# Sixteen experts' weights kept in on-chip memory from before the expert stage

### Which function is being tuned?

```python
x = x + L0_xattn(layernorm(x), ctx)            # 16 heads
x = x + L0_ffn(layernorm(x))                   # y = sum_e C[n,e] * (W[e] @ x[n]), twice, gelu between
x = x + L1_xattn(layernorm(x), ctx)            # 16 heads, no projections
x = x + L1_ffn(layernorm(x))                   # below

# L1_ffn: per sequence, 64 experts, top 8, hidden size 192
probs = softmax(x @ router_w.T); w, ids = top_k(probs, 8)
h = silu(xb @ w_gate[e]) * (xb @ w_up[e])      # xb: the rows that go to expert e
y = h @ w_down[e]
out = segment_sum(y * w, token) + shared(x)
```

### What was edited?

The weights of experts 0, 4, 8, ..., 60 are copied from the inputs to a buffer in DRAM, one expert per sequence from sequence 8 to 23, right behind a load of the context. In the last sequence's part of the order they are loaded from there into the memory of the mixtures' weights: three experts ahead of the last context load, four behind the first of the last two halves' max rows, nine behind the second's. The ring of five serves the other 48 experts. ScalarE gets one Silu on two numbers ahead of the first expert.

```diff
--- before.py
+++ after.py
@@ -73,6 +73,7 @@
 }
 SCATTER = tuple(177.209 + 2.5 * i for i in range(16))
 LAST = {2: {"d_swap": 178.6, "d_down": 180}, 1: {"d_up": 160, "d_swap": 166, "d_down": 168}}
+KEEP = (104, 104.1, 104.2) + (112.7,) * 4 + (123,) * 9
 LAST_SCATTER = {3: (166, 1.6), 2: (164.2, 1), 1: (164.2, 0.1)}
 W_MIX = tuple(10 * s + 1 + 2 * k for s in range(4) for k in range(3))
 
@@ -100,6 +101,7 @@
                     at = table[kind, h]
                     for i, p in enumerate(at):
                         placed.append((SUBS * b + HALF[kind][h] + p, (what, *job, i) if len(at) > 1 else (what, *job)))
+    placed += [(SUBS * (NB - 1) + p, ("keep", i)) for i, p in enumerate(KEEP)]
     placed.sort(key=lambda v: v[0])
     yield from (piece for _, piece in placed)
     for e in range(NE + 2):
@@ -250,6 +252,7 @@
         empty_rows = row[0][:, 0, :]
 
         NW, NX, NY, NID = 5, 8, 6, 8
+        KEPT, EVERY = len(KEEP), NE // len(KEEP)
         WGU = 2 * DT * FH
         gate_flat = [exps_flat[:, i * WGU:(i + 1) * WGU] for i in range(3)]
         gate_flat += [t[:, :, :, :].rearrange("p i t n -> p (i t n)")[:, 0:WGU] for t in (row_mem, x_mem[:, NY // 2:NXB])]
@@ -257,6 +260,10 @@
         down_flat = [exps_flat[:, 3 * WGU + i * 2 * D:3 * WGU + (i + 1) * 2 * D] for i in range(3)]
         down_flat += [ctx_o[:, :, :].rearrange("p t d -> p (t d)"), v_x[0][:, :, :, :].rearrange("p t h r -> p (t h r)")]
         down_mem = [t[0:FC, 0:2 * D].rearrange("p (a d) -> p a d", a=2) for t in down_flat]
+        kept = [t[:, :, :, :].rearrange("p l a d -> p (l a d)").bitcast(F32)[:, i * (WGU + 2 * D):(i + 1) * (WGU + 2 * D)]
+                for w in wmix for t in w for i in range(KEPT // 4)]
+        kept_gu = [t[:, 0:WGU].rearrange("p (u a f) -> p u a f", u=2, a=DT) for t in kept]
+        kept_down = [t[0:FC, WGU:].rearrange("p (a d) -> p a d", a=2) for t in kept]
         erow = [t[:, :, :].rearrange("p n s -> p (n s)")[:, i * ROW:(i + 1) * ROW].bitcast(F32)
                 for t in q_st for i in range(3)][0:NX]
         eid = [sidx[0][:, 0, i:i + 1] for i in range(NID)]
@@ -272,6 +279,8 @@
 
         gates = misc[:, :].rearrange("p (t n) -> p t n", t=TILES)[:, :, NE:NE + FH]
 
+        gu_dram = nc.dram_tensor("kept_gate_up", (KEPT,) + tuple(wgu_in.shape[1:]), F32, kind="Internal").ap()
+        down_dram = nc.dram_tensor("kept_down", (KEPT,) + tuple(wd_in.shape[1:]), F32, kind="Internal").ap()
         q_dram = nc.dram_tensor("q_parts", (2 * NB, D, 3, S), F32, kind="Internal").ap()
         k_dram = nc.dram_tensor("k_parts", (2, NB, D, 3, S), F32, kind="Internal").ap()
 
@@ -285,6 +294,7 @@
         c_out = sems("out_store", 2)
         c_scat = sems("dispatch", 2)
         c_gu, c_down = sems("gate_up_in", NW), sems("down_in", NW)
+        c_copy, c_kept = sem("kept_copy"), sems("kept_in", 4)
         c_er = sems("expert_rows", NX)
 
         p_const = sem("pool_const")
@@ -336,6 +346,26 @@
 
             return kind == "C" and b == NB - 1 and j % 2 == 1
 
+        def ring_no(e):
+
+            return e - e // EVERY - 1
+
+        def ring_expert(n):
+            return n + n // (EVERY - 1) + 1
+
+        def gate_up_of(e):
+
+            if e % EVERY == 0:
+                return kept_gu[e // EVERY], c_kept[e // EVERY // (KEPT // 4)], 8 * KEPT
+            n = ring_no(e)
+            return ewgu[n % NW], c_gu[n % NW], 16 * (n // NW + 1)
+
+        def down_of(e):
+            if e % EVERY == 0:
+                return kept_down[e // EVERY], c_kept[e // EVERY // (KEPT // 4)], 8 * KEPT
+            n = ring_no(e)
+            return down_mem[n % NW], c_down[n % NW], 16 * (n // NW + 1)
+
         def out_rows(b):
             return out_pad[b * S:(b + 1) * S, :].rearrange("(t p) d -> p t d", p=P)
 
@@ -391,6 +421,16 @@
                     sp.wait_ge(p_c, min(NB, b + 4))
                     sp.wait_ge(p_v, b)
                     sp.e.dma_start(ctx_tok[:, :, :], ctx_in[b].rearrange("(t p) d -> p t d", p=P)).then_inc(c_ctx, 16)
+                    i = b - (NB - KEPT) // 2
+                    if 0 <= i < KEPT:
+                        sp.e.dma_start(gu_dram[i], wgu_in[EVERY * i]).then_inc(c_copy, 16)
+                        sp.e.dma_start(down_dram[i], wd_in[EVERY * i]).then_inc(c_copy, 16)
+                elif what == "keep":
+                    i, = a
+                    sp.wait_ge(t_mix, 2 * L * NB - L * (i < KEPT // 2))
+                    sp.wait_ge(c_copy, 32 * KEPT)
+                    sp.e.dma_start(kept_gu[i], gu_dram[i]).then_inc(c_kept[i // (KEPT // 4)], 16)
+                    sp.e.dma_start(kept_down[i], down_dram[i]).then_inc(c_kept[i // (KEPT // 4)], 16)
                 elif what == "ctx_split":
                     b, = a
                     sp.wait_ge(a_c, b + 1)
@@ -447,8 +487,8 @@
                         sp.wait_ge(v_w, CHUNKS)
 
                         def load_expert(n):
-                            sp.e.dma_start(ewgu[n], wgu_in[n]).then_inc(c_gu[n], 16)
-                            sp.e.dma_start(down_mem[n], wd_in[n]).then_inc(c_down[n], 16)
+                            sp.e.dma_start(ewgu[n], wgu_in[ring_expert(n)]).then_inc(c_gu[n], 16)
+                            sp.e.dma_start(down_mem[n], wd_in[ring_expert(n)]).then_inc(c_down[n], 16)
 
                         for n in range(3):
                             load_expert(n)
@@ -466,15 +506,17 @@
                                 load_expert(3)
                                 load_expert(4)
                 elif what == "e_gate":
-                    e = a[0] + NW
-                    if e < NE:
-                        sp.wait_ge(t_eg, e - NW + 1)
-                        sp.e.dma_start(ewgu[e % NW], wgu_in[e]).then_inc(c_gu[e % NW], 16)
+                    e, = a
+                    n = ring_no(e) + NW
+                    if e % EVERY and ring_expert(n) < NE:
+                        sp.wait_ge(t_eg, e + 1)
+                        sp.e.dma_start(ewgu[n % NW], wgu_in[ring_expert(n)]).then_inc(c_gu[n % NW], 16)
                 elif what == "e_down":
-                    e = a[0] + NW
-                    if e < NE:
-                        sp.wait_ge(t_ed, e - NW + 1)
-                        sp.e.dma_start(down_mem[e % NW], wd_in[e]).then_inc(c_down[e % NW], 16)
+                    e, = a
+                    n = ring_no(e) + NW
+                    if e % EVERY and ring_expert(n) < NE:
+                        sp.wait_ge(t_ed, e + 1)
+                        sp.e.dma_start(down_mem[n % NW], wd_in[ring_expert(n)]).then_inc(c_down[n % NW], 16)
                     e = a[0] + NX
                     if e < NE:
                         sp.wait_ge(v_ey, e - NX + 1)
@@ -712,6 +754,8 @@
                     act.e.copy(sT, misc[0:FC, :].rearrange("p (f s) -> p f s", f=2)).then_inc(a_sT, 1)
                 elif what == "e_turn":
                     e, = a
+                    if e == 0:
+                        act.e.activation(low_rows[0:2, :], low_rows[0:2, :], ACT.Silu)
                     act.wait_ge(t_et, e + 1)
                     if e >= 4:
                         act.wait_ge(t_eg, e - 3)
@@ -1346,7 +1390,8 @@
                 elif what == "e_gate":
                     e, = a
                     pe.wait_ge(a_ex, e + 1)
-                    pe.wait_ge(c_gu[e % NW], 16 * (e // NW + 1))
+                    w, there, count = gate_up_of(e)
+                    pe.wait_ge(there, count)
                     pe.wait_ge(v_eh, e - 1)
                     pe.wait_ge(v_mix, 4 * L * NB)
                     pe.wait_ge(v_max, 4 * HALVES)
@@ -1355,17 +1400,18 @@
                             j = 2 * u + f
                             for dt in range(DT):
                                 m = pe.e.matmul(mixp[e % 2][0:FC, j * P:(j + 1) * P],
-                                                ewgu[e % NW][:, u, dt, f * FC:(f + 1) * FC], exT[e % 4][:, dt, :],
+                                                w[:, u, dt, f * FC:(f + 1) * FC], exT[e % 4][:, dt, :],
                                                 start=(dt == 0), stop=(dt == DT - 1))
                     m.then_inc(t_eg, 1)
                 elif what == "e_down":
                     e, = a
                     pe.wait_ge(v_eh, e + 1)
-                    pe.wait_ge(c_down[e % NW], 16 * (e // NW + 1))
+                    w, there, count = down_of(e)
+                    pe.wait_ge(there, count)
                     pe.wait_ge(v_ey, e - 1)
                     pe.wait_ge(a_e, 4 * HALVES)
                     for f in range(2):
-                        m = pe.e.matmul(bank2[e % 2][:, 0:D], ehid[e % 2][:, f, :], down_mem[e % NW][:, f, :],
+                        m = pe.e.matmul(bank2[e % 2][:, 0:D], ehid[e % 2][:, f, :], w[:, f, :],
                                         start=(f == 0), stop=(f == 1))
                     m.then_inc(t_ed, 1)
                     if e % 2:
```

### What did one profiled run look like?

One profiled execution on the slowest core, in us unless ns is written; L12 is line 12 of the kernel. 1 busy time (PEld: TensorE's weight loads), 2 busy tenths in 40 slices (PEclk: granted clock), 3 DMA queues, 4 the chain that ended last, 5 costly groups with the idle time before them and its releaser, 6 DMA issues. The chain is left out here.

```text
span 2944.7 us, 60947 instructions
## 1 busy us (share of the span) xinstructions
PE 2672.1 (91%) x23496; PEld 2250.0 (76%) x23496; DVE 2222.4 (75%) x6041; ACT 1060.2 (36%) x1557; POOL 818.0 (28%) x862
## 2 busy tenths in 40 slices
PE   2599999999999999999999999999999999756886
PEld 1388888888888888888888888888888887636775
DVE  2478888888888888888888888888888887533332
ACT  1323444444344443444344433344444443211111
POOL 1000122232223322222222222222332222334334
PEclk6599999999999999999999999999999999857998
DMA  7624444444443344334344434333443331227886
GB/s 207 180 73 103 100 127 130 126 122 115 108 106 100 98 103 102 100 94 94 95 102 102 102 102 96 93 96 99 102 98 95 92 84 42 44 37 208 223 218 129
DMA packets 321061, 327.29 MB, mean 111 GB/s; under 512 B 45389, under 2 KB 302111, under 8 KB 320772
## 3 DMA queue, kind: packets, MB, share of 16 engines
q1 hardware_dynamic: 286980, 304.23, 40.3%
q0 software_dynamic: 33792, 19.17, 3.7%
HBM read 182.21 MB, written 212.37 MB: 134 GB/s over the span
## 5 line engine op out<-in xcount | busy, mean ns | idle before, releaser
L675 ACT ACTIVATE exps<-second 128x1024 f32<-128x1024 f32 x512 | 525.6, 1027 | 757.0 <-PE second L1172 732.7
L569 POOL DMA_INDIRECT expert_slots<-row_mem,sidx x512 | 506.9, 990 | 1005.1 <-PE first L1154 670.0
L1252 PE MATMUL mixp<-w_h,r_part_h 128*128 128x256 f32 x3072 | 667.6, 298 | 11.4 <-DVE hid L938 6.5
L846 DVE TENSOR_REDUCE nm<-first 128x4 f32<-128x1024 f32 x508 | 618.6, 1218 | 29.1 <-PE first L1154 25.6
L1252 PE MATMUL mixp<-w_h,r_part_l 128*128 128x256 f32 x3072 | 611.1, 280 | 0.0
L1252 PE MATMUL mixp<-w_l,r_part_h 128*128 128x256 f32 x3072 | 610.7, 280 | 0.0
L1252 PEld LDWEIGHTS mixp<-w_h,r_part_h 128*128 128x128 f32 x3072 | 468.6, 189 | 62.3 <-DVE hid L938 23.5
L1252 PEld LDWEIGHTS mixp<-w_l,r_part_h 128*128 128x128 f32 x3072 | 469.8, 189 | 0.0
L1252 PEld LDWEIGHTS mixp<-w_h,r_part_l 128*128 128x128 f32 x3072 | 469.7, 188 | 0.0
L938 DVE SCALAR_TENSOR_TENSOR x_mem<-mixp,C,x_mem 128x256 f32<-128x256 f32 x768 | 334.4, 477 | 77.6 <-PE mixp L1252 73.2
L938 DVE SCALAR_TENSOR_TENSOR hid<-mixp,C,hid 128x256 f32<-128x256 f32 x704 | 301.4, 476 | 108.4 <-PE mixp L1252 108.1
(11 more groups left out here) (223 smaller groups left out, 3620.0 us busy)
## 6 DMA issues: line engine op xcount, KB each, us to landing
kst<-k_parts SPq DMA_DIRECT2D x256, 192.0 KB
qst<-q_parts SPq DMA_DIRECT2D x256, 192.0 KB
q_parts<-nat_h SPq DMA_DIRECT2D x128, 256.0 KB
k_parts<-ctx_part_h SPq DMA_DIRECT2D x64, 256.0 KB
k_parts<-nat_h SPq DMA_DIRECT2D x64, 256.0 KB
q_parts<-nat_l SPq DMA_DIRECT2D x64, 256.0 KB
exps<-in_wgu SPq DMA_DIRECT2D x39, 384.0 KB
expert_slots<-row_mem SPq DMA_DIRECT2D x8, 1284.0 KB, 10.7
```

Source lines behind the costliest of these rows:

```text
L569: pool.e.indirect_dma_start(out=slots_dram, out_offset=bass.IndirectOffsetOnAxis(ap=sidx[b % 2][:, t, k:k + 1], axis=0), in_=row[b % 2][:, ...
L675: act.e.activation(exps[:, j % NU, :, :, :].rearrange("p k t s -> p (k t s)"), second[:, :, :].rearrange("p k s -> p (k s)"), ACT.Exp, sca ...
L846: dve.e.tensor_reduce(nm[u % 2][:, :, 2 * j:2 * j + 2].rearrange("p t k -> p k t"), (mixp_mem if in_mixp(b, kind, j) else first)[:, :, :]. ...
L1252: m = pe.e.matmul(mixp[q % 2][:, t * D:(t + 1) * D], src[i][:, dt, t * P:(t + 1) * P], wmix[n][j][:, l, dt, :], start=(k == 0), stop=(k == ...
```

### How long did it take before?

| | |
|---|---|
| median of 3 runs | 2950.48 us (2947.49 to 2954.35) |
| profiled execution | 2946.47 us |
| its span | 2944.7 us |
| TensorE matmul busy | 2672.1 us, 91% |
| VectorE busy | 2222.4 us, 75% |
| ScalarE busy | 1060.2 us, 36% |
| GpSimd busy | 818.0 us, 28% |
| DMA, mean over the span | 327.29 MB, 111 GB/s |

### Did it help?

Run time stayed within half a per cent, down by 0.22%.

| | before | changed |
|---|---|---|
| median of 17 runs each | 2950.88 us (2945.95 to 2956.84) | 2945.74 us (2937.22 to 2950.70) |
| profiled execution, its span | 2946.47, 2944.7 us | 2937.22, 2935.4 us |

The ratio is 0.9978, with a 95% interval of 0.9968 to 0.9987: faster by 0.22%, or 6.5 us (3.8 to 9.4); the medians lie 5.1 us apart. The profiled execution of the changed kernel is the fastest of its 17, so its 9.3 us flatter the change.

The account below looks back on a forecast made before the run. The prediction took the landing of each pair's adds, 31 cycles of 8.14 us, to bound the end. Terms -8 - 1 + 1 + 0.5, about -8, became -10 with faster lighter pairs: 2940.5 us, range 2928 to 2952.

Parts of the forecast that it names:

- The adds' cycle sets the end: Expert stage: a pair's two output adds wait for the previous pair's to land; 31 cycles of 8.14 us set the end.
- A cycle loses 0.32 us by its bytes, less as the rest closes up, 8 us in all: Expert stage: 20% fewer bytes per pair cut the 1.62 us surplus by 0.32 us, 10 us over 31 cycles, counted as 8.
- The ring's loads end a pair sooner, 1 us: End of the expert stage: the ring reads further ahead, so weight loads end about one pair sooner, gaining 1 us.
- Pairs with a load less fall near 6.5 us, 2 us more: Expert stage: pairs with one load less may fall near 6.5 us, taking the gain from about 8 to 10 us.
- The drain loses 1 us and the copies 0.5 us: Drain: four experts' loads end just before the second half's max rows, costing 1 us; the 16 DRAM copies add 0.5 us.
- The copies cost nothing in the sequences: Sequences: the 16 copies within DRAM fall under a busy TensorE, costing 0 to 1 us in all.
- Silu's table ahead gives nothing: First expert: Silu's 1.28 us table load runs during TensorE's 3.58 us of first products, so moving it gives nothing.

### Why was the prediction close, and which step missed?

The forecast was 2940.5 us, a gain of 10 us; the ratio gives 6.5 us (3.8 to 9.4) and the medians 5.1 us.

The main cause of the outcome: the experts' stage is paced by a cycle in which a pair's adds into the output must land before the next pair's are issued. Weight loads that run at the same time stretch that landing, and taking a quarter of them away shortened the cycle by 0.27 us, from 8.14 to 7.87 us. 31 cycles give 8.3 us. About 3 to 4 us of that are paid back for bringing the sixteen experts' weights in by another way, which leaves 4.3 to 5.3 us, inside the measured interval.

The largest term of the forecast was right. Three small ones missed, all to the same side: 1 us and 2 us of gain that did not come, and a cost in the drain that was, by the best estimate, put about 2 us too low. Together they are half of the forecast gain, and the range of 2928 to 2952 us was wide enough to hold them.

- **The adds' cycle sets the end: right.** With all weight loads past the fifth expert left out, the cycle fell to 6.91 us, from 8.14 and 8.38 us in two profiles of before, and the time by 42 us. Whether the loads hold up the adds in the DMA engines or in the memory behind them, no run tells. The Trainium skill, "DMA: Bandwidth & Descriptors", section "Queues, rings and completion order", says that a DMA engine takes turns between the queues that have work for it, one packet at a time. By that rule the adds slow down with the traffic beside them, and these cycles agree.
- **A cycle loses 0.32 us by its bytes, less as the rest closes up, 8 us in all: right.** It went from 8.14 to 7.87 us in the first pair of profiles. On another occasion, on one chip, it was 8.42 us with all loads in the ring against 8.15 and 8.12 us with a quarter kept: 0.28 us, 8.5 us. Leaving out all later weight loads, 78% of the bytes that are not adds, fits the same rule: the cycle has a surplus of 1.62 us over the 6.52 us that it takes at the end, 78% of this is 1.26 us, and the cycle fell by 1.23 us from 8.14 us (1.47 us from 8.38 us).
- **The ring's loads end a pair sooner, 1 us: not seen.** The last five cycles lie between 6.4 and 6.9 us in both profiles, and the sixth from the end is above 8.3 us in both.
- **Pairs with a load less fall near 6.5 us, 2 us more: wrong.** Cycles from a pair with a kept expert to one without went from 8.23 to 7.97 us, the others from 8.04 to 7.77 us. In the two other profiles with a quarter kept they were 8.37 and 7.91 us, 8.12 and 8.11 us. Neither kind came near 6.5 us.
- **The drain loses 1 us and the copies 0.5 us: too low by the best estimate, and in the wrong place.** The sum placed the cost ahead of the transfers that carry the second half's maxima of the softmax rows, where it did not arise: they went out at 2606.90 us against 2611.32 us before, 4.42 us ahead, the same lead as before them. In the profile of the changed kernel 3.5 us go behind that, between GpSimd's first scatter of the drain and the last residual add that it makes for the attention (22.4 us against 18.9 us), while nine experts' weights fill the queues (DMA share 0.97). With copies and loads made but not used the kernel took 3.2 us more (0.6 to 5.9). With the memory used but nothing loaded into it, it was 10.9 us faster than before (7.4 to 14.5), 4.4 us better than with the loads, though these two intervals overlap. So the best estimate of the term is 3 to 4 us and not 1.5. That loads and copies cost something is shown by the first of these runs; that it is more than 1.5 us is likely and not shown, as its interval reaches down to 0.6 us.
- **Where in the drain it is paid stays open.** ScalarE waits twice in that stretch, in most of the profiles for something that they do not name. The first wait was 5.0 and 5.8 us in the two profiles in which nine loads ran through it and 2.2 to 3.7 us in the six others, the second 8.8 and 9.6 us against 6.1 to 8.2 us. The second ends in the copy of the attention's output, which the program holds only for TensorE's product: in the changed kernel that ended at 2624.2 us and the copy began 6.9 us later, before it was 4.1 us. The queues that carry instructions moved nothing from 2615 to 2640 us in any profile, so no code loading is seen in these waits. With the nine loads held behind this copy the kernel was 12.4 us faster than before (7.7 to 17.1), 5.9 us better than the change as made, though the two intervals overlap; the second wait was still 8.2 us, with the queues empty. With the loads alone, unused, the same delay moved 3.2 us only to 2.1 us (-0.6 to 4.7), no difference that holds. That the loads lengthen ScalarE's waits is therefore suggested by two profiles and not shown.
- **The copies cost nothing in the sequences: right, as far as traces show.** From sequence 8 to 23, where they are made, the changed kernel's lead over before went from 2.0 to 2.3 us, while the DMA share from 900 to 1900 us rose from 0.40 to 0.43. Against the same profile of before, four others with the copies lost 0.3 to 2.3 us over these sequences, and two without them 0.7 and 1.1 us. The copies were not left out by themselves.
- **Silu's table ahead gives nothing: right by the trace.** The table's load of 1.28 us, drawn forward by one Silu on two numbers, went from 2679.11 to 2652.86 us. The first Silu of an expert still started with the end of TensorE's first products, 3.61 us after their start before and 3.30 us now, and TensorE's own time for them had shrunk by as much (3.58 to 3.26 us). It was not timed alone. The Trainium skill, "ScalarE activation tables: per-element evaluation and per-set limits", section "What a function is on this engine", puts a switch between table sets at 1283 ns. The trace agrees, and before the change that time ran under TensorE's work.

### What carries over to other kernels?

Where small transfers form a chain (each waits for the one before to land), bulk traffic can lengthen the chain even when no engine waits for the bulk itself. Here the surplus of a cycle under load over a cycle without, times the share of bytes removed, priced it well: 0.32 us forecast, 0.27 us measured. Check in the program which wait a row's bracket can mean: here the rows named VectorE where GpSimd waited for a landing. Bytes moved into a stretch with empty queues were not free: they cost 3.2 us here (0.6 to 5.9), so time such a move by itself, together with the change as made. A difference of 0.2% needs many runs: the profiled pair showed 9.3 us for a gain of 6.5 us, and equal work gave cycles from 8.14 to 8.49 us.

### What did the hardware show unexpectedly?

The adds' cycle differs between profiles of equal work: with all weights in the ring it was 8.14, 8.38, 8.42 and 8.49 us, and 0.3 us in each of 31 cycles is as much as the whole change. In the drain, ScalarE waited 6.1 to 9.6 us ahead of one copy in all eight profiles, for something that the profile doesn't name, with the DMA queues full or empty.
